# A transformer layer on eight cores: the projected query chunk is copied out of its PSUM bank before it is rotated

## The edit

VectorE reads the bank once, adds the bias and writes an f32 copy `qf` in SBUF. A new semaphore tells TensorE that the bank is free after this pass; before, it was the semaphore of the three products. The three products are then plain multiplications that read the copy. The sum into `Qb` stays as it was, and so does the rotation of the keys and of head 0's queries.

```diff
--- before.py
+++ after.py
@@ -121,6 +121,7 @@
     Vb = at("Vb", 136, [128, 2, 16, VW], BF16)
     wqs = [at("wq_first", 188, [128, 16, 128], BF16), at("wq_odd", 200, [128, 16, 128], BF16),
            at("wq_even", 144, [128, 16, 128], BF16)]
+    qf = at("qf", 148, [128, 512], F32)
     P = [at(f"P{i}", 152 + 2 * i, [128, 2, 512], BF16) for i in range(4)]
     avt = at("avt", 176, [128, 16, 256], BF16)
     Qb = [at(f"Qb{i}", 184 + 4 * i, [128, 2048], BF16) for i in range(2)]
@@ -208,6 +209,7 @@
     s_av = sem("av_scaled")
     s_avst = [sem(f"av_stored{i}") for i in range(4)]
     s_q = sem("q_matmuls_done")
+    s_qf = sem("q_biased")
     s_qmul = sem("q_rope_products_done")
     s_qadd = sem("q_rope_sum_done")
 
@@ -653,7 +655,7 @@
                 if c == 0:
                     E.wait_ge(s_wq[1 if h % 2 else 2], 16 * ((h + 1) // 2 if h % 2 else h // 2))
                 if i >= 1:
-                    E.wait_ge(s_qmul, i)
+                    E.wait_ge(s_qf, i)
             mm = E.matmul(pq[:], w[:, f, :], xo[:, f, c * 512:(c + 1) * 512], start=(f == 0), stop=(f == 15))
             if f == 15:
                 mm.then_inc(s_q, 1)
@@ -861,7 +863,12 @@
             E.wait_ge(s_kadd, NU)
         else:
             E.wait_ge(s_qadd, i)
-        rope_products(E, pq[:], bq[:, h:h + 1], tao[:, cols], tbo[:, cols], 512).then_inc(s_qmul, 1)
+
+        E.tensor_scalar(qf[:], pq[:], bq[:, h:h + 1], None, ALU.add).then_inc(s_qf, 1)
+        E.wait_ge(s_qf, i + 1)
+        E.tensor_mul(p1[:, 0:512], qf[:], tao[:, cols])
+        E.tensor_mul(p2[0:64, 0:512], qf[64:128], tbo[64:128, cols])
+        E.tensor_mul(p2[64:128, 0:512], qf[0:64], tbo[0:64, cols]).then_inc(s_qmul, 1)
         E.wait_ge(s_qmul, i + 1)
         E.tensor_add(Qb[h % 2][:, cols], p1[:, 0:512], p2[:, 0:512]).then_inc(s_qadd, 1)
 
```

## What the kernel has to compute

```python
qkv = x @ w_qkv.T + b_qkv
q, k, v = ...                                # (B, H, T, D), D = 128
def _apply_rope(x, sin, cos):
    x1, x2 = x[..., 0::2], x[..., 1::2]
    r1 = x1 * cos - x2 * sin
    r2 = x1 * sin + x2 * cos
    return jnp.stack([r1, r2], axis=-1).reshape(x.shape)
q, k = _apply_rope(q, sin, cos), _apply_rope(k, sin, cos)
att = jnp.einsum('bhtd,bhsd->bhts', q, k) * scale       # causal mask, softmax, @ v
```

## The kernel as it stood

| what | value |
|---|---|
| time, lowest of 3 runs | 4702.7 us |
| profiled execution's own time / its span | 4702.75 / 4700.1 us |
| TensorE busy, share of the span | 4530.1 us, 96% |
| ScalarE busy, share of the span | 1209.0 us, 26% |
| VectorE busy, share of the span | 1116.9 us, 24% |
| attention stage (940 to 1722 us) | 782.0 us |
| TensorE / ScalarE / VectorE busy in it | 683.3 / 529.8 / 284.4 us |

### Profiler output for the unedited kernel

The page is one execution under the profiler, slowest core; times in us unless marked ns, Lnnn a source line. Parts: engine busy times, 40 slices in busy tenths (PEclk is TensorE's granted clock), DMA queues, the critical chain, the costliest instruction groups (busy, mean ns, idle before and its releaser), DMA issues.

```text
span 4700.1 us, 60674 instructions; the slowest of 8 cores (4690.1 to 4700.1 us)
## 1 busy us (share of the span) xinstructions
PE 4530.1 (96%) x24576; PEld 2203.4 (47%) x24576; DVE 1116.9 (24%) x1675; ACT 1209.0 (26%) x1108; POOL 134.7 (3%) x246
## 2 busy tenths in 40 slices
PE   7999999988888888999999999999999999999998
PEld 3444444455555554544444444444444444444444
DVE  1112566633333324520000000000000011111121
ACT  0000000066666673332222222222222210211112
POOL 1000000000000000000000000000000000000000
PEclk9999999999999999999999999999999999999999
DMA  9531322262222223333433422332223264746456
GB/s 161 107 78 64 77 74 78 67 121 68 56 64 72 58 78 139 122 110 101 143 129 126 146 99 92 108 102 98 92 90 102 98 204 181 248 179 235 168 210 222
DMA packets 185887, 559.85 MB, mean 119 GB/s; under 512 B 13840, under 2 KB 110224, under 8 KB 149136
## 3 DMA queue, kind: packets, MB, share of 16 engines
q0 software_dynamic: 50976, 251.77, 20.1%
q1 hardware_dynamic: 134640, 304.21, 18.6%
HBM read 498.88 MB, written 107.48 MB: 129 GB/s over the span
## 4 chain that ended last, share of the span: by engine, by line
PE 92%; DVE 4%; DMA 2%; issue 1%; ACT 0%; DVEq 0%; POOL 0%; SPq 0%; ACTq 0%; POOLq 0%
PE gps L728 19%; PE ups L728 19%; PE y2p L776 19%; PE pk L592 10%; PE pv L551 9%; PE py L714 5%; PE pq L657 5%; PE avp L642 4%; PE sps L611 3%; DVE p L794 1%; DVE p L795 1%; DVE p L793 1%; DMA xo<-xT 1%; DMA bvs<-bv 1%; DMA xr<-xown 0%
## 5 line engine op out<-in xcount | busy, mean ns | idle before, releaser
L728 PE MATMUL gps<-y,wgu 128*128 128x512 bf16 x4096 | 904.9, 379 | 1.7 <-ACT y L981 1.7
L728 PE MATMUL ups<-y,wgu 128*128 128x512 bf16 x4096 | 904.9, 379 | 0.0
L776 PE MATMUL y2p<-wdc,hq 128*128 128x512 bf16 x4096 | 884.2, 379 | 0.0
L975 ACT ACTIVATE P<-sps 128x1024 bf16<-128x1024 f32 (+3 forms) x640 | 562.6, 895 | 278.4 <-PE sps L611 264.4
L728 PEld LDWEIGHTS gps<-y,wgu 128*128 128x128 bf16 x4096 | 400.3, 98 | 485.1 <-issue 1.9
L728 PEld LDWEIGHTS ups<-y,wgu 128*128 128x128 bf16 x4096 | 401.2, 98 | 482.9
L776 PEld LDWEIGHTS y2p<-wdc,hq 128*128 128x128 bf16 x4096 | 400.8, 98 | 483.3
L924 DVE SCALAR_TENSOR_TENSOR hst<-ups,usc_sb,gsl 128x1024 bf16<-128x1024 f32 x128 | 164.3, 1283 | 1604.8 <-PE ups L728 1585.7
L1066 ACT ACTIVATE gsl<-gps,gsc_sb 128x1024 bf16<-128x1024 f32 x128 | 142.6, 1114 | 1079.3 <-PE gps L728 1079.3
L642 PE MATMUL avp<-Vb,P 128*128 128x129 bf16 x4352 | 363.6, 221 | 41.1 <-DVE P L877 20.3
L642 PEld LDWEIGHTS avp<-Vb,P 128*128 128x128 bf16 x4352 | 301.2, 98 | 190.4 <-issue 54.5
(11 more groups left out here) (79 smaller groups left out, 2119.1 us busy)
## 6 DMA issues: line engine op xcount, KB each, us to landing
hq<-h_sp SPq DMA_DIRECT2D x52, 2048.0 KB, 8.9
stg<-gw POOLq DMA_DIRECT2D x64, 1024.0 KB, 5.8
stg<-uw POOLq DMA_DIRECT2D x64, 1024.0 KB, 5.1
stg<-dw POOLq DMA_DIRECT2D x64, 1024.0 KB, 6.5
h_sp<-hst SPq DMA_DIRECT2D x128, 256.0 KB, 2.1
v_sp<-vst SPq DMA_DIRECT2D x32, 528.0 KB, 3.7
Vb<-v_sp SPq DMA_DIRECT2D x32, 528.0 KB, 7.6
k_sp<-kst SPq DMA_DIRECT2D x64, 256.0 KB, 2.4
```

What stands on the lines that cost most here:

```text
L728: mm = E.matmul(acc[:, c * 512:(c + 1) * 512], w[:, f, :], y1[:, th * 8 + c * 4:th * 8 + c * 4 + 4, f, :], start=(f == 0), stop=(f == 15))
L776: mm = E.matmul(y2p[bank][:], hq[q][:, i, k * 128:(k + 1) * 128], w[:, i % 8, :], start=(q == 0 and i == 0), stop=(q == 3 and i == 15))
L975: E.activation(P[g % 4][:, :, c0:512], sps[g % 2][:, :, c0:512], AF.Exp, scale=SCALE).then_inc(s_exp, 1)
```

## On the chip

About level: a run takes 0.44% less time than it did.

The kernel became faster by 0.44%: the ratio of its time to that of the kernel before is 0.9956, with a 95% interval of 0.9944 to 0.9969. It took 4678.85 to 4683.62 us, the kernel before 4702.63 to 4703.78 us; runs in which a die of the chip showed a lower clock are left out of these and all later times. The predicted time was 4664 us, so about half of the predicted 39 us came.

What follows compares the result with a forecast made beforehand. The prediction took TensorE, busy 683 of 782 us in the attention stage, as held mainly by the query projection's PSUM bank (65.9 us of waits). Sum: 4702.7 - 33 - 13 + 7 = about 4664 us, range 4648 to 4692 us.

Steps and rivals of the forecast that it cites:

- The bank's wait would vanish: Query projection's PSUM bank: freed about 1.5 us sooner, more than the 1.12 us waited; 59 waits, 65.9 us, should vanish.
- After a head's second and third chunk: Rotations after which no mask follows soon on VectorE: 30 x 1.1 = 33 us gained.
- At the change of head the wait turns into one for the mask: At 14 places the bank's wait becomes one for mask and scaling; TensorE loses about 0.5 us each: +7 us.
- After the first chunk 0.2 us for masks and exponentials: After a head's first chunk, 0.2 us allowed for masks and the exponential: 15 x 0.9 = 13 us gained.
- The strongest way to a slower kernel: TensorE stays tied to VectorE's chain at all 59 places, losing 0.6 us at each: about 4738 us.

## Looking back

### Why the prediction was wrong

The forecast was a gain of 39 us; about 21 us came. Its direction and the mechanism of the gain were right. Two terms were mis-sized, by some 7 and 2.4 us, and the largest, about 14 us for TensorE's clock, was missing.

**The main cause.** VectorE's earlier release of the bank took away all of TensorE's 59 waits for it, 65.9 us. It was given back in two ways, both at places where masks queue behind a rotation that has grown from 2.24 to 2.81 us: 30.2 us of new waits for masks and 5.1 us more for the scaling of finished bands, and, on the slowest core, about 9 x 1.54 = 14 us lost to nine stretches of 3.4 us in which TensorE ran at half clock after the stall at the change of head. With the rotation's products and sum moved behind those masks, and the copy left where the change put it, the kernel took 4625.3 to 4625.8 us: from 1010 us to the last projection matmul no half-clock interval, and in the whole stage up to there no wait for a mask.

**The bank's wait would vanish: right.** The copy took 0.744 us, not the 0.69 us assumed for a plain pass, and freed the bank about 1.5 us earlier all the same. No wait for the bank is left. After a head's second and third chunk nothing took its place, as foreseen.

**At the change of head the wait turns into one for the mask: right, a little undersized.** The forecast had TensorE lose 0.5 us more than the 1.12 us waited before, 1.62 us in all. The trace shows 1.53 us for the mask and 0.34 us for the scaling, 1.87 us, at nearly every one. Over the 14 changes the masks come to 20.0 us and the scaling to 5.1 us, about 2.4 us more than forecast.

**After the first chunk 0.2 us for masks and exponentials: wrong.** The step that failed is the allowance "15 x 0.9 = 13 us gained", the 1.12 us of the bank's wait less 0.2 us at 15 places. TensorE waits about 0.7 us there. With only the first chunk's rotation moved out of the way, the waits for masks fell by 10.5 us, 0.7 us for each of the 15 places. That is some 7 us off: the masks of a head's steps 7 and 8 come while the last product and the sum still run, and once TensorE has no wait for the bank it gets there a microsecond sooner than before.

**TensorE's clock was taken as constant: the missing term, and the step that cost most.** The forecast counted a stall at its own length. In the kernel before, a stop of about 1.1 us at the changes of head left the granted clock at 1.00. The stop of 1.53 us, with 0.34 us more soon behind it, was followed by 3.4 us at 0.50 at 3 to 10 of 13 changes of head, by core; a stop of 2.20 us, made by one more VectorE pass of 0.69 us, at 11 to 13 of them, and that kernel was no faster than the one before (ratio 0.9995, 0.9983 to 1.0007). The trace of the kernel before could have warned: at its last change of head, where no wait for the bank comes in between, it has a stop of 1.53 to 1.62 us for the mask and one of 0.34 us for the scaling, and seven of eight cores ran 3.4 us at half clock behind it. With the stop at the change of head removed alone the intervals vanished on all cores, although TensorE was busier; this kernel took 4637 to 4639 us. Cores of one run with equal waits differ by 1.54 us of time for each interval. The Trainium skill's page "TensorE: Matmul & The Clock Gate", section "HAM oscillation — how this bites in real kernels", describes a kernel that falls to half clock again at each tile because of a wait. Here the trace agrees in kind, with the wait on VectorE's queue in the place of a transfer, but not in length: the page draws waits of about 3 to 5 us, and here 1.53 us with 0.34 us behind it was enough.

**The sum.** For the stage between the first and the last projection matmul, slowest core against slowest core (the cost of starting again after a stall is worked out at the end):

| term | us |
|---|---|
| waits for the bank | -65.9 |
| waits for masks | +30.2 |
| waits for the scaling (17.7 to 22.8) | +5.1 |
| loads of keys, at the first change of head above all (9.2 to 7.6) | -1.6 |
| half clock, 9 intervals of 1.54 | +13.9 |
| 15 stalls fewer of all kinds (118 to 103), 0.18 us each in starting again | -2.7 |
| sum | -21.0 |
| measured (777.7 to 758.3) | -19.4 |

Without the half-clock intervals the stage would take about 744 us by the line through the cores, a gain of 33 us, which is near the forecast of 39 us; the first chunk's masks explain most of what is left. The strongest way to a slower kernel that the forecast named, a loss at all 59 places, did not happen: at 30 of them, behind the second and third chunk, nothing was lost.

### What to carry to other kernels

When a buffer is released earlier by splitting one pass into more, look at what queues behind the longer chain on the same engine: here the copy belonged first, and the products behind the masks that TensorE wanted next, which turned a ratio of 0.9956 into 0.9838. A stop of the matmul engine can cost its length and a stretch at half clock behind it, so read the granted clock in small windows after every new stall, and on all cores, since the slowest core sets the time.

### What the runs showed of the hardware that had not been expected

A stall costs more than its row in the table of waits. With both rotations moved, the longest stage of any core shrank by 777.7 - 703.2 = 74.5 us. Of that the waits explain 64.1 us: the 65.9 us for the bank went, and the other waits of that core came to 1.8 us more. The rest is 10.4 us over 59 stalls, 0.18 us each; worked out for each core by itself it is 9 to 13 us. It stands in the rows as busy time: one projection matmul has a length of 0.38 us, but four in a row take 1.02 us, so one more costs (1.02 - 0.38) / 3 = 0.21 us, and 0.38 - 0.21 = 0.17 us of each row is hidden behind the next matmul unless a stop comes between. The two figures agree, but the profile models the ends of matmuls, so this reading is a likely one and not shown by an experiment of its own. It would also account for most of what two kernels gained beyond their expected times: 43 stalls fewer than the changed kernel, 8 of 9 us, with the rotations of the first and last chunk moved, and 28 fewer, 5 of 7 us, with that of the last chunk alone.

Cores with the same work and the same waits differed by up to 11 us in one stage (748.8 to 759.8 us), through the number of half-clock intervals alone as far as the rows show.
